# Writing out the 13 middle turns of a fused attention and channel-mix kernel

### What is the reference?

```python
xn = layernorm(x)                                   # over the last axis, 256
k, q, v = xn @ Wk.T + bk, xn @ Wq.T + bq, xn @ Wv.T + bv
scores = where(causal, q @ k.T * 256 ** -0.5, -inf)  # 512 x 512 per batch
attn = softmax(scores) @ v
x_prev = shift xn down by one token, zeros first
xr = mu_r * xn + (1 - mu_r) * x_prev
xk = mu_k * xn + (1 - mu_k) * x_prev
ffn = sigmoid(xr @ W_r.T) * (square(relu(xk @ W_k.T)) @ W_v.T)
out = x + attn + ffn
```

### Which lines change?

Each of the five loops becomes a loop of the generating program, so that the 13 turns (12 on SP) stand in the instruction stream one after the other, and each wait has a constant. The order of data instructions, their operands and the semaphores are the same.

```diff
-            with sp.Fori(LOOP[0], B - 3) as b:
+            for b in range(LOOP[0], B - 3):
                 load_ahead(b)
                 store(b)
...
-            with pe.Fori(*LOOP) as b:
+            for b in range(*LOOP):
                 turn(b, True)
...
-            with sc.Fori(*LOOP) as b:
+            for b in range(*LOOP):
                 turn(b, True)
...
-            with dv.Fori(*LOOP) as b:
+            for b in range(*LOOP):
                 turn(b, True, True)
...
-            with gp.Fori(*LOOP) as b:
+            for b in range(*LOOP):
                 turn(b, True, True)
```

### What does the profiler show before the change?

One profiled execution on the slowest core, in us unless ns is written; L12 is line 12 of the kernel. 1 busy time (PEld: TensorE's weight loads), 2 busy tenths in 40 slices (PEclk: granted clock), 3 DMA queues, 4 the chain that ended last, 5 costly groups with the idle time before them and its releaser, 6 DMA issues.

```text
span 414.2 us, 7881 instructions
## 1 busy us (share of the span) xinstructions
PE 391.6 (95%) x2692; PEld 361.6 (87%) x2692; DVE 334.8 (81%) x673; ACT 229.4 (55%) x517; POOL 217.3 (52%) x163
## 2 busy tenths in 40 slices
PE   5877999999999999999999999999999999999996
PEld 3776998998899999889998889899889989989996
DVE  2899879797887979789697978979788796976854
ACT  3558365464836547473554747456474745648460
POOL 6375535557453555735356573535756354574731
PEclk8899999999999999999999999999999999999999
DMA  7300030300203030030302003030110301010011
GB/s 226 129 2 1 2 101 2 101 0 12 89 0 101 0 97 5 0 101 0 101 0 73 28 0 101 0 101 0 52 49 0 101 0 51 0 45 9 0 52 51
DMA packets 18761, 18.47 MB, mean 45 GB/s; under 512 B 832, under 2 KB 18752, under 8 KB 18752
## 3 DMA queue, kind: packets, MB, share of 16 engines
q1 hardware_dynamic: 18048, 17.83, 13.6%
q10 hardware_dynamic: 544, 0.52, 0.4%
q0 software_dynamic: 160, 0.01, 0.2%
HBM read 9.97 MB, written 8.39 MB: 44 GB/s over the span
## 4 chain that ended last, share of the span: by engine, by line
DVE 38%; issue 34%; POOL 14%; PE 8%; ACT 2%; DMA 2%; DVEq 1%; POOLq 0%; ACTq 0%
DVE xn L515 11%; POOL y L742 8%; DVE attn L633 5%; DVE mixk L534 5%; DVE mixr L534 5%; DVE pT_lo L620 4%; DVE x_lo L526 3%; POOL rstd L691 3%; PE psum L220 2%; PE psum L222 2%; PE psum L221 2%; POOL mixr_lo L695 2%; DMA bias<-in_L_attn_bk 2%; DVE ffn L641 2%; PE psum L283 1%
## 5 line engine op out<-in xcount | busy, mean ns | idle before, releaser
L695 POOL TENSOR_TENSOR mixk_lo<-mixk,mixk_hi 128x1024 fp32r<-128x1024 f32 x16 | 38.7, 2420 | 63.1 <-ACT mixk_hi L417 63.1
L691 POOL TENSOR_TENSOR rstd<-var_eps,neg_half 128x4 f32<-128x4 f32 x16 | 16.3, 1021 | 90.7 <-DVE var_eps L507 90.7
L463 ACT ACTIVATE probs<-psum,neg_max 128x512 f32<-128x512 f32 (+1 forms) x64 | 33.5, 526 | 45.8 <-DVE neg_max L602 44.8
L515 DVE TENSOR_SCALAR xn<-x_all,mv,rstd 128x256 f32 (+1 forms) x64 | 58.4, 954 | 0.0
L220 PE MATMUL psum<-v_hi,pT_hi 128*128 128x256 f32 x160 | 46.7, 292 | 5.6 <-DVE pT_lo L620 5.6
L417 ACT ACTIVATE mixk_hi<-mixk 128x1024 fp32r<-128x1024 f32 x16 | 17.1, 1066 | 60.0 <-DVE mixk L534 60.0
L728 POOL TENSOR_TENSOR act<-relu 128x512 f32<-128x512 f32 x32 | 34.3, 1090 | 22.8 <-ACT relu L470 22.8
L222 PE MATMUL psum<-v_hi,pT_lo 128*128 128x256 f32 x160 | 45.2, 283 | 0.0
L221 PE MATMUL psum<-v_lo,pT_hi 128*128 128x256 f32 x160 | 45.2, 283 | 0.0
L731 POOL TENSOR_TENSOR act_lo<-act,act_hi 128x512 fp32r<-128x512 f32 x32 | 41.1, 1306 | 2.2 <-ACT act_hi L476 0.7
L695 POOL TENSOR_TENSOR mixr_lo<-mixr,mixr_hi 128x1024 fp32r<-128x1024 f32 x16 | 38.6, 2411 | 0.0
(11 more groups left out here) (116 smaller groups left out, 1310.6 us busy)
## 6 DMA issues: line engine op xcount, KB each, us to landing
x_all<-in_L_attn_x SPq DMA_DIRECT2D x15, 512.0 KB, 4.0
out<-y SPq DMA_DIRECT2D x15, 512.0 KB, 3.1
x_all<-in_L_attn_x SPq DMA_DIRECT2D x2, 256.0 KB, 3.9
out<-y SPq DMA_DIRECT2D x4, 128.0 KB, 1.7
raw_q<-in_L_attn_Wq ACTq DMA_DIRECT2D x1, 256.0 KB, 3.8
raw_k<-in_L_attn_Wk ACTq DMA_DIRECT2D x1, 256.0 KB, 4.7
y<-in_L_ffn_W_k SPq DMA_DIRECT2D x1, 256.0 KB, 6.0
raw_v<-in_L_attn_Wv SPq DMA_DIRECT2D x1, 256.0 KB, 7.3
```

What stands on the lines that cost most here:

```text
L463: nc.scalar.activation(probs[:, PROB_AT[i]:PROB_AT[i] + (i + 1) * P], score_tile(i, (i + 1) * P), ACT.Exp, bias=neg_max[:, i:i + 1], accum ...
L515: nc.vector.tensor_scalar(xn[:, t, :], x_all[:, b, t, :], mv[:, t, 0:1], rstd[:, t:t + 1], ALU.subtract, ALU.mult).then_inc(xn_ready, 1)
L691: nc.gpsimd.tensor_tensor(rstd[:, :], var_eps[:, :], neg_half[:, :], ALU.pow).then_inc(rstd_ready, 1)
L695: nc.gpsimd.tensor_tensor(lo[:, :, :], whole[:, :, :], f32(hi[:, :, :]), ALU.subtract).then_inc(lo_ready, 1)
```

### How fast was the old version?

| what | before |
|---|---|
| median of the runs, us | 415.68 |
| span of the profiled execution, us | 414.2 |
| PE busy, us and share of the span | 391.6 (95%) |
| PE weight load (PEld) busy | 361.6 (87%) |
| DVE busy | 334.8 (81%) |
| ACT busy | 229.4 (55%) |
| POOL busy | 217.3 (52%) |
| DMA, mean rate over the span | 45 GB/s |
| instruction queues q8 and q14 | 5 packets, 0.08 MB, and 4 packets, 0.03 MB |

### Did it help?

The edit hardly moved the run time (+0.22%).

Written out, the kernel takes 416.63 us (median of 20 runs), beside 415.66 us of the kernel before in runs of the same series: a ratio of 1.0022 with a 95% interval of 1.0014 to 1.0030. That is 0.97 us more, between 0.6 and 1.2 us.

The account below looks back on a forecast made before the run. TensorE was taken to bound the loop. From 415.7 us the prediction took 0.1 us for the loop's end and 0.4 us for shorter register work, giving 415.2 us, with 8 chances in 10 for 410.5 to 420.5.

Parts of the forecast that it names:

- three outcomes: Whole kernel's time against before: faster by over 0.2% 0.34, within 0.2% 0.37, slower by over 0.2% 0.29.
- The sum: Whole kernel: 415.7 us less 0.1 for the loop's end and 0.4 for shorter register work, giving 415.2 us.
- TensorE bounds the loop, and loses time to two waits for VectorE: Looped turn: TensorE busy 23.84 of 24.38 us; waits for pT_lo and attn cost 0.27 us each, 7.0 us in 13 turns.
- Nothing to win at the loop's end: Seam between turns on TensorE: step 0.13 us against about 0.12, so branch and registers cost 0.01 us a turn, 0.13 in 13.
- 0.03 us a turn from shorter register work on the other engines: VectorE and ScalarE: register work mostly hidden behind back-to-back data instructions, so only 0.03 us a turn allowed, 0.4 us in all.
- The strongest way to the other side, code loading, at 427.4 us: TensorE's weight load: if its waits load written-out code, 0.98 us in each of 12 more turns adds 11.7 us.

### Why was the prediction wrong in its direction?

The prediction gave 415.2 us, a little faster and within 0.2%; measured are 416.63 us, 0.97 us slower, inside its range of 410.5 to 420.5 but on the other side. Of its three outcomes it gave the least, 0.29, to the one that came, slower by over 0.2% (the ratio is 1.0022, with an interval from 1.0014 to 1.0030, so only just). That the range holds the result is owed to its width of 10 us and not to its reasons.

**The cause.** Writing out the turns moved the wait for VectorE's attn sums, the last to come before TensorE's t product, from the weight load to a separate wait instruction ahead of it. The weight load then starts 0.115 us after attn is finished, not 0.053, and TensorE stands idle there: a turn takes 24.463 us for 24.399, and 13 x 0.064 = 0.83 us of the measured 0.97. With the waits put in another order, attn first, the written-out kernel took 415.68 us against 415.60 of the kernel before; with that same order in the kernel with all its loops, where the late wait goes to a register instruction with another wait instruction behind it, the time was 417.69 us. The remaining 0.14 us of the 0.97 is inside the interval of the measurement and has no cause shown.

**The step that failed.** The sum took the change as pure removal: fewer branches and registers on each engine, every wait otherwise as it was, so 0.1 us and 0.4 us to gain and nothing to lose. But a wait with a constant is not placed like a wait with a register. Which of several waits ends up on the weight load itself changed, and no term of the sum stood for that. The rows held the hint: idle time of 3.9 us in 4 times on the weight load with "issue" as its end. The prediction read it as possible code loading. In the trace of the kernel before, all four are waits in written-out code: one ahead of turn 0, one for pT_lo in turn 0, and two for attn, in turns 0 and 14, where the weight load stands 0.115 us behind attn as it does in every turn of the kernel after.

**TensorE bounds the loop, and loses time to two waits for VectorE.** Right, and it is why 0.06 us count at all. But the prediction added the two waits, 0.27 us each, to 0.54 us a turn that could at most be returned, and they don't add up so: both places became slower by 0.06 us, and it is the wait for attn that sets the turn. With the attn wait alone put back on its weight load the turn took 24.389 us, as short as in the loop, though pT_lo's place was still 0.064 us late; with the pT_lo wait alone put back the kernel took 416.79 us.

**Nothing to win at the loop's end.** Right, and more so than the sum had it. The 0.01 us a turn that the prediction put down to branch and registers is a rounding of the two start times: the two matmuls are 120 ns apart in every turn, with the branch and without, so this 0.1 us was not there to gain.

**0.03 us a turn from shorter register work on the other engines.** The prediction allowed 0.4 us in all for it, a choice and not a reading. None of it shows: with TensorE looped and all other engines written out, the ratio to before was 1.0006 (0.9997 to 1.0015). VectorE did save time, inv_sum came 0.087 us earlier in each turn, but its next wait, for ScalarE's xT, grew from 11.5 to 12.6 us with all turns written out, which is 13 x 0.085 us.

**The strongest way to the other side, code loading, at 427.4 us.** It did not happen, and the prediction had argued against it. 0.34 MB in place of 0.08 were loaded for TensorE, and the written-out kernel with its waits reordered, which loads the same 0.34 MB, is as fast as the loop. That argument, that a window in written-out turn 14 has TensorE busy 24.17 of 24.40 us, holds for a wait of 0.98 us, but a window's sum is too coarse to show the 0.063 us that the same turn loses at attn.

### What carries over to other kernels?

Where an instruction has several waits, look in the sequencer's records at which semaphore the instruction itself holds: the one that comes last should be there, and those done long before should stand on the separate wait ahead of it. With constants the wait written first stayed on the weight load here; in the loop with registers the waits written ahead of a threshold's computation went to the register and wait instructions, and the late wait written last stayed on the weight load. So a change from one to the other can ask for another order. A weight load whose idle time ends in "issue" where it ended in another engine's work before is the sign of it. Branches and registers that ran while the engine still had work queued cost nothing that shows here. One wait instruction between the last semaphore and the work cost 0.063 us in each turn at the place that sets the turn, and 0.02 us at most at a place that another wait follows.

### What did the runs show of the hardware?

The price of a separate wait for a late semaphore is very steady: over the 13 turns the weight load starts 0.053 us after VectorE's end with no instruction between, and 0.115 us with one wait. With a register instruction and a wait it is 0.207 or 0.208 us in eleven turns, and 0.237 and 0.239 us in two.

The compare-and-branch at the loop's end is recorded with a median of 208 ns on TensorE, 56 ns on VectorE and 45 ns on ScalarE (number of executions, then duration ns min/median/max):

```profile
L381 PEldq COMPARE_BRANCH  x13: 76/208/233, 75.1 to 367.9; - x13
...
L660 DVEq COMPARE_BRANCH  x13: 50/56/62, 78.0 to 370.8; - x13
...
L489 ACTq COMPARE_BRANCH  x13: 40/45/50, 77.4 to 370.2; - x13
```

The Trainium skill gives about 108 ns for it in "Advanced Engine Details and Errata", Control Flow Timing; no engine here shows that figure, and on TensorE none of it reached the matmuls, since the branch of turn 5 ran from 20.77 to 20.97 us into it while the next turn's first score matmul came at 22.8 us.

Loading four times the code for TensorE, 21 packets in place of 5 during 400 us, left no mark on the time: with the waits in the better order the ratio to before was 0.9998 (0.9989 to 1.0006).
